# Softmax of layer 0: dividing the exponentials on GpSimd before they are turned, instead of scaling the outputs after

## What was changed

GpSimd multiplies each unit's exponentials with their inverse sums in place (`normalise`), and only then are they turned. The buffers of the exponentials, the sums and the inverses are three instead of two; from the second pair on a unit is turned one unit later than before. The spread, turned and copied inverse sums are gone, and so is the multiplication of the outputs, which ScalarE now copies plainly. Where the lines stand in the lists of TensorE, ScalarE and VectorE changes with it; the last two turns move behind the loop.

```diff
-        PR = sb("PR", [P, 2, 2, S])
+        PR = sb("PR", [P, 3, 2, S])
         OT = sb("OT", [P, S])
-        RB = sb("RB", [P, TILES, 2, DH])
-        RT = sb("RT", [P, S])
         NMAX = sb("NMAX", [P, 2, 2])
-        RSUM = sb("RSUM", [P, 2, TILES, 2])
-        RINV = sb("RINV", [P, TILES, 2])
+        RSUM = sb("RSUM", [P, 3, 2])
+        RINV = sb("RINV", [P, 3, 2])
...
+        def normalise(pool, c):
+
+            pool.wait_ge(inv_ready, c + 1)
+            for s in range(2):
+                last = nc.gpsimd.tensor_scalar(PR[:, c % 3, s, :], PR[:, c % 3, s, :], RINV[:, c % 3, s:s + 1], None, ALU.mult)
+            last.then_inc(p_ready, 1)
...
 def gpsimd(pool):
+            for c in range(TILES - 1):
+                normalise(pool, c)
...
-            for n in range(PAIRS):
-                pool.wait_ge(inv_ready, n + 1)
-                if n:
-                    pool.wait_ge(r_ready, n)
-                nc.gpsimd.tensor_scalar(RB[:], RINV[:].unsqueeze(3).broadcast_to([P, TILES, 2, DH]), 1.0, 1.0,
-                                        ALU.mult, ALU.mult).then_inc(rb_ready, 1)
+            for c in range(TILES - 1, UNITS):
+                normalise(pool, c)
...
 def tensor(pe):
             def turn(c):
 
-                pe.wait_ge(exp_ready, c + 1)
+                pe.wait_ge(p_ready, c + 1)
                 if c:
                     pe.wait_ge(ta_copied, c)
                     pe.wait_ge(tb_copied, c)
-                if c % TILES == 0 and c >= TILES:
-                    pe.wait_ge(r_copied, c // TILES)
                 for s in range(2):
                     for t in range(TILES):
                         a = (TILES * s + t) * DH
                         for r, rows in enumerate(HALVES):
-                            last = nc.tensor.transpose(PS[:, 4 + r, a:a + DH], PR[rows, c % 2, s, cols(t)], ident[rows, rows])
+                            last = nc.tensor.transpose(PS[:, 4 + r, a:a + DH], PR[rows, c % 3, s, cols(t)], ident[rows, rows])
                 last.then_inc(t_ready, 1)
-
-            def inverse_sums(n):
-
-                pe.wait_ge(rb_ready, n + 1)
-                if n + 1 < PAIRS:
-                    pe.wait_ge(ta_copied, TILES * (n + 1))
-                else:
-                    pe.wait_ge(exp_ready, UNITS - 1)
-                for t in range(TILES):
-                    last = nc.tensor.transpose(PS[:, inverse_bank(n), cols(t)], RB[:, t, :, :].rearrange("p s d -> p (s d)"), ident[:])
-                last.then_inc(r_ready, 1)
...
                 scores(n, 0)
                 if n >= 2:
                     if n + 2 < PAIRS:
-                        pe.wait_ge(o_scaled, n - 1)
+                        pe.wait_ge(o_copied, n - 1)
                         project((WKH, WKL), n + 2, 6, k_ready)
                     project_out(n - 2)
-                turn(c - 1)
+                turn(c - 2 if n > 1 else c - 1)
                 scores(n, 1)
...
-                inverse_sums(n - 1)
                 if n + 2 < PAIRS:
...
                     outputs(0, 0)
-                turn(c)
+                else:
+                    turn(c - 1)
                 scores(n, 2)
                 if n > 1:
                     outputs(n - 1, 0)
...
-                turn(c + 1)
+                turn(c)
                 scores(n, 3)
                 if n > 1:
                     outputs(n - 1, 2)
                 outputs(n - 1, 3)
-                turn(c + 2)
+                turn(c + 1)
...
-            pe.wait_ge(o_scaled, PAIRS - 1)
+            project_out(PAIRS - 2)
+            turn(UNITS - 2)
             last_outputs(0, 6)
             turn(UNITS - 1)
-            inverse_sums(PAIRS - 1)
-            project_out(PAIRS - 2)
             pe.wait_ge(exp_ready, UNITS)
             last_outputs(1, 0)
...
 def scalar(act):
                 act.wait_ge(max_ready, c + 1)
-                if c >= 2:
-                    act.wait_ge(t_ready, c - 1)
-                if c % TILES == 0 and c >= 2 * TILES:
-                    act.wait_ge(inv_ready, c // TILES - 1)
+                if c >= 3:
+                    act.wait_ge(t_ready, c - 2)
                 for s in range(2):
-                    last = nc.scalar.activation(PR[:, c % 2, s, :], PS[:, 2 * (c % 2) + s, :], ACT.Exp,
-                                                bias=NMAX[:, c % 2, s:s + 1],
-                                                accum_out=RSUM[:, c // TILES % 2, c % TILES, s:s + 1])
+                    last = nc.scalar.activation(PR[:, c % 3, s, :], PS[:, 2 * (c % 2) + s, :], ACT.Exp,
+                                                bias=NMAX[:, c % 2, s:s + 1], accum_out=RSUM[:, c % 3, s:s + 1])
                 last.then_inc(exp_ready, 1)
...
-            def copy_inverse(n):
-                act.wait_ge(r_ready, n + 1)
+            def copy_outputs(n):
+                act.wait_ge(o_ready, n + 1)
                 if n:
-                    act.wait_ge(o_scaled, n)
-                nc.scalar.activation(RT[:], PS[:, inverse_bank(n), :], ACT.Copy).then_inc(r_copied, 1)
+                    act.wait_ge(wo_ready, n)
+                nc.scalar.activation(OT[:], PS[:, 6, :], ACT.Copy).then_inc(o_copied, 1)
...
                 c = TILES * n
+                exps(c)
                 if 2 <= n < PAIRS - 2:
                     stage_high(n + 2, 1, 6)
-                exps(c)
-                copy_turned(c - 1)
-                copy_inverse(n - 1)
+                copy_turned(c - 2 if n > 1 else c - 1)
+                if n > 1:
+                    copy_turned(c - 1)
                 exps(c + 1)
...
-                copy_turned(c)
                 exps(c + 2)
                 if n == 1:
                     stage_high(3, 1, 7)
+                copy_turned(c)
+                exps(c + 3)
                 copy_turned(c + 1)
-                exps(c + 3)
-                copy_turned(c + 2)
+                copy_outputs(n - 1)
+            copy_turned(UNITS - 2)
             copy_turned(UNITS - 1)
-            copy_inverse(PAIRS - 1)
...
 def vector(dve):
-            def invert(n):
-
-                dve.wait_ge(exp_ready, TILES * (n + 1))
-                if n:
-                    dve.wait_ge(rb_ready, n)
-                nc.vector.reciprocal(RINV[:], RSUM[:, n % 2, :, :]).then_inc(inv_ready, 1)
-
-            def scale_outputs(n):
-                dve.wait_ge(o_ready, n + 1)
-                dve.wait_ge(r_copied, n + 1)
-                if n:
-                    dve.wait_ge(wo_ready, n)
-                nc.vector.tensor_tensor(OT[:], PS[:, 6, :], RT[:], ALU.mult).then_inc(o_scaled, 1)
+            def invert_sums(c):
+
+                dve.wait_ge(exp_ready, c + 1)
+                if c >= 3:
+                    dve.wait_ge(p_ready, c - 2)
+                nc.vector.reciprocal(RINV[:, c % 3, :], RSUM[:, c % 3, :]).then_inc(inv_ready, 1)
...
+            invert_sums(0)
             copy_turned(0)
+            invert_sums(1)
             row_max(2)
...
+            invert_sums(2)
             row_max(3)
...
+                invert_sums(c - 1)
                 row_max(c)
-                invert(n - 1)
                 if n >= 2:
                     accumulate(n - 2)
-                copy_turned(c - 1)
+                copy_turned(c - 2 if n > 1 else c - 1)
+                invert_sums(c)
                 row_max(c + 1)
...
-                copy_turned(c)
+                if n > 1:
+                    copy_turned(c - 1)
                 row_max(c + 2)
+                invert_sums(c + 1)
                 if 2 <= n < PAIRS - 2:
                     stage_low(n + 2, 0, 7)
-                copy_turned(c + 1)
+                copy_turned(c)
                 if n == 1:
                     stage_low(3, 1, 7)
+                invert_sums(c + 2)
                 row_max(c + 3)
                 if n == 1:
                     dve.wait_ge(ffn_done, 1)
                     chain(nc.vector.scalar_tensor_tensor(X1[:], X1[:], 0.5, X[:], ALU.mult, ALU.add))
-                scale_outputs(n - 1)
-                copy_turned(c + 2)
-            invert(PAIRS - 1)
+                copy_turned(c + 1)
+            invert_sums(UNITS - 1)
+            copy_turned(UNITS - 2)
+            accumulate(PAIRS - 2)
             copy_turned(UNITS - 1)
-            accumulate(PAIRS - 2)
-
-            dve.wait_ge(r_copied, PAIRS)
+
             dve.wait_ge(wo_ready, PAIRS - 1)
             for t in range(TILES):
                 half = t // 2
                 dve.wait_ge(o_ready, PAIRS + half)
-                nc.vector.tensor_tensor(OT[:, cols(t)], PS[:, 6 * (1 - half), cols(t % 2)], RT[:, cols(t)],
-                                        ALU.mult).then_inc(o_scaled, 1)
+                nc.vector.tensor_copy(OT[:, cols(t)], PS[:, 6 * (1 - half), cols(t % 2)]).then_inc(o_copied, 1)
```

(12 more changed lines are left out.)

## What the kernel has to compute

```python
def _L0_attn_ref(x, kernel, WO):
    b, s, _ = x.shape
    h, d = (kernel.shape[1], kernel.shape[3])
    q = jnp.einsum('bsm,hmd->bhsd', x, kernel[0])
    k = jnp.einsum('bsm,hmd->bhsd', x, kernel[1])
    v = jnp.einsum('bsm,hmd->bhsd', x, kernel[2])
    scale = jnp.float32(1.0 / (d * d * h))
    scores = jnp.einsum('bhsd,bhtd->bhst', q, k) * scale
    attn = jax.nn.softmax(scores, axis=-1)
    out = jnp.einsum('bhst,bhtd->bhsd', attn, v)
    out = jnp.transpose(out, (0, 2, 3, 1)).reshape(b, s, d * h)
    out = jnp.einsum('bsf,fm->bsm', out, WO[0])
    return out
...
xn = _layernorm(x, axis=-1)
x = x + _L0_attn_ref(xn, ...) + _L0_ffn_ref(xn, ...)
xn = _layernorm(x, axis=-1)
x = x + _L1_attn_ref(xn, ...) + _L1_ffn_ref(xn, ...)
```

## The kernel as it stood

| | |
|---|---|
| time, median of 3 runs | 228.13 us (212.34 to 228.31) |
| the profiled execution: time | 212.37 us |
| its span (slowest core) | 210.7 us |
| the cores' spans | 209.1 to 210.7 us |
| TensorE busy (matmul) | 192.8 us, 92% |
| VectorE busy | 149.5 us, 71% |
| ScalarE busy | 133.9 us, 64% |
| GpSimd busy | 43.9 us, 21% |
| the chain that ended last | TensorE 58%, VectorE 28%, ScalarE 5% |
| granted TensorE clock by core | 0.993 to 1.0 |

### One profiled run, no edit

One profiled execution on the slowest core, in us unless ns is written; L12 is line 12 of the kernel. 1 busy time (PEld: TensorE's weight loads), 2 busy tenths in 40 slices (PEclk: granted clock), 3 DMA queues, 4 the chain that ended last, 5 costly groups with the idle time before them and its releaser, 6 DMA issues.

```text
span 210.7 us, 4362 instructions; the slowest of 8 cores (209.1 to 210.7 us)
## 1 busy us (share of the span) xinstructions
PE 192.8 (92%) x1715; PEld 131.3 (62%) x1715; DVE 149.5 (71%) x271; ACT 133.9 (64%) x294; POOL 43.9 (21%) x53
## 2 busy tenths in 40 slices
PE   6788999989999999999998999968899888999994
PEld 6665675555474655637463576844555465899983
DVE  2667887698788787879586648889999959532321
ACT  2367957658776775867577651667799872663540
POOL 4090031000010100101010001902737859000000
PEclk9999999999999999999999999999999999999999
DMA  6999900000000000000000000000680004362001
GB/s 109 308 297 333 302 17 5 0 2 0 3 0 3 0 3 0 0 5 0 3 0 5 0 3 2 0 0 3 170 228 4 3 0 106 128 108 67 0 5 50
DMA packets 6245, 11.95 MB, mean 57 GB/s; under 512 B 832, under 2 KB 1344, under 8 KB 6224
## 3 DMA queue, kind: packets, MB, share of 16 engines
q1 hardware_dynamic: 6224, 11.66, 19.8%
HBM read 11.36 MB, written 0.29 MB: 55 GB/s over the span
## 4 chain that ended last, share of the span: by engine, by line
PE 58%; DVE 28%; ACT 5%; DMA 4%; issue 3%; SPq 0%; DVEq 0%; ACTq 0%
PE PS L389 13%; PE PS L346 8%; PE PS L362 7%; DVE LEFT L1263 6%; DVE TOP L1264 5%; DMA WRAW<-w_qkv 4%; PE PS L1027 3%; PE PS L1039 3%; PE PS L1055 3%; DVE NMAX L661 2%; PE PS L408 2%; PE PS L373 2%; DVE G L1298 2%; DVE QK L70 2%; PE PS L515 2%
## 5 line engine op out<-in xcount | busy, mean ns | idle before, releaser
L556 ACT ACTIVATE PR<-PS,NMAX 128x512 f32<-128x512 f32 x64 | 43.5, 687 | 24.2 <-DVE NMAX L661 24.1
L661 DVE TENSOR_REDUCE NMAX<-PS 128x2 f32<-128x1024 f32 x32 | 39.0, 1222 | 1.5 <-PE PS L346 0.2
L346 PE MATMUL PS<-QK 64*128 64x512 f32 x192 | 30.2, 419 | 0.6 <-DVE QK L70 0.6
L667 DVE COPY PT<-PS 128x512 f32<-128x512 f32 x32 | 22.0, 688 | 11.7 <-PE PS L362 11.7
L362 PEld LDWEIGHTS PS<-ident,PR 64*128 64x128 f32 x512 | 18.6, 138 | 17.5 <-issue 15.7
L1393 POOL TENSOR_TENSOR A<-A,causal 128x512 f32<-128x512 f32 x16 | 24.0, 1524 | 18.2 <-ACT A L1163 18.2
L389 PE MATMUL PS<-PT,V 128*64 128x512 f32 x112 | 27.3, 605 | 0.3 <-DVE X L750 0.3
L362 PE MATMUL PS<-ident,PR 64*128 64x64 f32 x512 | 22.7, 228 | 1.4 <-ACT RT L571 0.8
L313 POOL TENSOR_SCALAR RB<-RINV 128x512 f32<-128x512 f32 x8 | 4.9, 617 | 88.1 <-DVE RINV L675 88.1
L1163 ACT ACTIVATE A<-PS 128x768 f32<-128x768 f32 (+2 forms) x16 | 19.0, 1234 | 3.8 <-PE PS L946 3.5
L564 ACT ACTIVATE PT<-PS 128x512 f32<-128x512 f32 x32 | 19.2, 600 | 2.1 <-PE PS L362 2.0
(11 more groups left out here) (225 smaller groups left out, 343.0 us busy)
## 6 DMA issues: line engine op xcount, KB each, us to landing
W1F<-w SPq DMA_DIRECT2D x8, 256.0 KB, 10.2
W2F<-w SPq DMA_DIRECT2D x8, 256.0 KB, 10.3
GT<-gate_scratch SPq DMA_DIRECT2D x8, 256.0 KB, 6.8
POS<-place_scratch SPq DMA_DIRECT2D x8, 256.0 KB, 4.4
WRAW<-w_qkv SPq DMA_DIRECT2D x3, 512.0 KB, 7.4
WO<-w_o SPq DMA_DIRECT2D x1, 512.0 KB, 9.1
X<-x SPq DMA_DIRECT2D x1, 256.0 KB, 3.1
RAW<-w_qk SPq DMA_DIRECT2D x1, 256.0 KB, 9.2
```

The source lines that it names most:

```text
L346: last = nc.tensor.matmul(PS[:, 2 * (c % 2) + s, :], QK[half, r, 0, qp, cols(i)], QK[half, r, 1, kp, :], start=(qp == 1), stop=(kp == 1))
L556: last = nc.scalar.activation(PR[:, c % 2, s, :], PS[:, 2 * (c % 2) + s, :], ACT.Exp, bias=NMAX[:, c % 2, s:s + 1], accum_out=RSUM[:, c // ...
L661: nc.vector.tensor_reduce(NMAX[:, c % 2, :], PS[:, b:b + 2, :], AX.X, ALU.max, negate=True).then_inc(max_ready, 1)
L667: nc.vector.tensor_copy(turned_half(n, i, 0), PS[:, 4, :].rearrange("p (k q) -> p k q", q=DH)).then_inc(ta_copied, 1)
```

## Expected

The prediction took TensorE as the limit where the change acts. About 1 us lost in the loop, 2 to 3 at the start and 3 less the last pair's gain at the end made some 5 over 212.37: 217.2 us, 213.2 to 221.2.

## Measured

Change in run time: +10.2%.

The kernel became slower: the ratio of its times to those of the kernel before is 1.102, 95% interval 1.0931 to 1.1109, or 233.0 to 236.1 us against 211.9 to 213.0. In some executions some cores are granted a lower TensorE clock than the others, whatever the kernel; these executions are left out, and since the profiled one of the change is among them, it is read here on core 0, whose clock did not fall with that of the slowest core.

The account below looks back on a forecast made before the run.

Parts of the forecast that it names:

- GpSimd keeps pace: Two added multiplies a unit, 1.24 us by the 0.62 us for the same shape, fit in a unit of about 3.2 us.
- 2 to 3 us for the start: First turn waits 1.2 us for GpSimd; fourth stands behind a reciprocal queued after low parts, plus 1.24 us.
- a gain in the last one: Last pair: an unsized gain, subtracted from the 3 us by which the last product moves.
- a wait of 0.6 to 0.7 us a pair for ScalarE's output copy: Each loop pair: ScalarE frees the output bank late, so the key projection starts near 84.0 instead of 83.30.
- 0.2 us for the first output product: Each pair: a row maximum and a low part precede VectorE's copy, delaying the first output product by 0.2 us.
- the loop gains nothing and loses about 1 us: Seven loop pairs: some 4 us saved on TensorE are given back by the new order; about 1 us lost.
- the four transposes saved: Each pair: four transposes of spread inverse sums leave TensorE, about 0.5 us of issue time, some 4 us over seven pairs.
- 3 us less what the last pair gains: End: last product, at 124.04, moves by this; turns' copies cost about 0.8 us each, output projection awaits two ScalarE copies.
- the prediction's total: Whole kernel: some 5 us of loss over the 212.37 us of the profiled execution.

## Review

### Why the prediction was wrong

The prediction gave 217.2 us, a loss of some 5 us; 233.0 to 236.1 were measured, a loss of about 21. The direction was right, the size was not.

The main cause of the measured outcome is the price of GpSimd's pass, the multiply of the exponentials: about 9 of the 21 us, the largest single share. The prediction took 0.62 us for a 128x512 multiply, from the spread of the inverse sums, and said that GpSimd keeps pace. The spread was an instruction of two operations with constants; the new multiply has one operation and a column of scalars, and takes 1.58 us. With constants in two operations, the order of all lists unchanged and the outputs undivided, a pass took 0.62 us and the kernel 222.9 to 224.5: about 9 us of the loss are the pass. Adding a second operation to the real multiply, with its column of scalars kept, brought it to 0.70 us and the kernel to 226.0 in the one run of it. So the step failed where a duration was borrowed from a row of the same shape and engine but another form. The Trainium skill (GPSIMD Engine Reference, section 4.1 Engine selection) says of elementwise work on GpSimd that "1-input is roughly line-rate". The form with two operations agrees, with 0.70 us beside 0.69 for VectorE's copy of that shape; the form with one, at 1.58, does not.

The cost was latency and not rate. The prediction said 2 to 3 us for the start, from waits of the first and the fourth turn alone, and 13.9 were measured: all of the first four turns waited for GpSimd, 9.2 us together, and TensorE ran part of that stretch at 1.2 GHz (granted clock 0.83 from 20 to 45 us). With the two-operation pass the start still lost 4 us (it ended at 47.71 us instead of 43.66 on core 0). The wait for the first output copy at its end is 1.88 us, where the prediction gave such a wait 0.6 to 0.7; the kernel before had 0.67 there. In pairs 3 to 6 GpSimd was busy for 12.36 of 12.88 us, and the stretch was as long with passes of 0.62 us (51.51 us) as with 1.58 (51.49).

The second cause was not in the sum at all: the seventh of the eight pairs of heads, with 4.9 us. The prediction worked from the steady pairs and a gain in the last one. In pair 7 VectorE makes the low parts of layer 1's weights (what the rounded high parts leave over), which wait for ScalarE, where the copy of the late turn now stands ahead of the exponentials and the weights. VectorE waited 2.35 us there in the kernel before too, and held up nothing of TensorE's; after the change it waited 3.25 us, and its copy of the late turn (the unit that is now turned one unit later), which TensorE needed, stood behind that wait: TensorE idled 3.66 us. Moving these low parts behind the next row maximum, with constants in the multiplies, brought the pair from 17.40 to 12.34 us and the kernel from between 222.9 and 224.5 down to 219.1 and 219.4 (on another chip, where the kernel before took 212.9 to 215.7). Moving only VectorE's copy ahead of them did not: the kernel stayed at 231.5 to 233.2 us with the slow pass, where VectorE's wait made GpSimd start late and two turns waited for GpSimd, and at 222.5 to 223.6 with the fast one, where the wait went on to ScalarE.

The middle and the end came near what was said. The prediction had a wait of 0.6 to 0.7 us a pair for ScalarE's output copy, and 0.2 us for the first output product; 0.51 and 0.23 were measured. It said that the loop gains nothing and loses about 1 us; pairs 3 to 6 lost 0.7, the four transposes saved included. For the end, it had 3 us less what the last pair gains; 1.2 were measured.

With fast passes and pair 7 mended, some 5 us of loss remain. That this is also the prediction's total is partly chance. On core 0 of that run 5.7 us are lost in the start alone, twice its term, and 1.2 at the end. TensorE's waits in the start are 0.90 and 1.87 us for GpSimd and 1.88 for the first output copy. No run took these away, so that account is read from the trace and not shown by an edit.

### What to carry to other kernels

Take an instruction's duration only from a row of the same form, with the same number of operations and kind of scalar, not merely the same shape and engine; where none exists, put both prices into the range. When work is delayed by one step in a pipeline of ordered lists, go through the odd rounds (the first, and those with extra work in them) and not just the steady one: here the steady rounds lost 0.7 us of 20.6. When an engine waits at the wrong place, move the step that waits; here, moving only the step that suffered passed the wait on to another engine.

### What the hardware showed that was not expected

On GpSimd a 128x512 fp32 multiply in place by a column of scalars takes 1.58 us with one operation and 0.70 us with a second operation that multiplies by 1.0; with two constants it takes 0.62. The instruction that does more is the faster one, by a factor of 2.3.

GpSimd was busy for 139.5 us on the page after, against 43.9 before, and the row maxima, copies and exponentials of the other engines kept their durations to within 2 ns.
